# A graph layer and a mixture of experts on one core: a rolled head, early loads, and two power operations on GpSimd

## The diff under test

The parameter `EARLY` goes from 5 to 4, which makes the first part 57 slots and the second 78. The straight head of the expert loop becomes four straight steps, one straight block and one rolled loop for the 32 steps with a late entry, seven straight steps, and then the main loop. The entry to be stored is copied to a ring of four by DVE, since a rolled step can't name its place. GpSimd gathers three slots ahead in place of two, and gathers slot 2 before the last stores of the graph stage. The table is read four steps earlier in relation to the end (its first reading is told by group and not by the last step). The norm's two columns are raised by one operation, which DVE's residual waits for, and the variances' four by a second. The norm's sums move to another PSUM bank, and waits between them and the ranks go. Weights are loaded two a step. The gate's product at the start comes after the first transposes, and only one of four stores is preceded by a semaphore increment (`hold`).

```diff
-    EARLY = 5
+    EARLY = 4
+    STORED = GROUPS - 2
...
-        norm_ps = bank_s[:, 0:NT]
+        norm_ps = bank_m[:, 512 + 320:512 + 320 + NT]
...
-        LATE_FIRST = 1
-        LATE = (GROUPS - EARLY - 1) * GT * TOP_K
+        LATE_FIRST, LATE = 4, (GROUPS - STORED) * GT * TOP_K
         NAME_B = LATE_FIRST + LATE + 2
-        HEAD = NAME_B + 3
-        E_ROLL = (HEAD, HEAD + (SLOTS - 3 - HEAD) // UNROLL * UNROLL - 1)
+        MAIN = NAME_B + 5
+        MAIN_LAST = MAIN + (SLOTS - 4 - MAIN) // UNROLL * UNROLL - 1
+        SEGMENTS = ((0, LATE_FIRST - 1, False, False), (LATE_FIRST, LATE_FIRST + 3, False, True),
+                    (LATE_FIRST + 4, LATE_FIRST + LATE - 1, True, True),
+                    (LATE_FIRST + LATE, MAIN - 1, False, False), (MAIN, MAIN_LAST, True, False),
+                    (MAIN_LAST + 1, SLOTS, False, False))
...
-                while loaded < loads and pieces_until(k + 3) >= loaded * PER_LOAD - 1:
-                    load_raw(loaded)
-                    loaded += 1
+                for n in range(loaded, min(loads, loaded + 2)):
+                    load_raw(n)
+                loaded = min(loads, loaded + 2)
...
-                if i == 0:
+                if i % 4 == 0:
...
-                hold(pool, held_pool)
+                    hold(pool, held_pool)
...
+            def store_late(s):
+                q = s.place(4)
+                wait(pool, late_ready, (s - LATE_FIRST).value(2, 2))
+                hold(pool, held_pool)
+                pool.indirect_dma_start(table[:, :], bass.IndirectOffsetOnAxis(late_row[:, q:q + 1], 0),
+                                        late_entry[:, q], None).then_inc(late_stored, 16)
...
+            def powers(k):
+                if is_batch(k - 2):
+                    wait(pool, normsq_ready, k - 1)
+                    pool.tensor_tensor(pow_out[:, k % 2, 0:NT], pow_in[:, k % 2, 0:NT], half[:, 0:NT],
+                                       ALU.pow).then_inc(norminv_ready, 1)
+                wait(pool, var_ready, k + 1)
+                pool.tensor_tensor(pow_out[:, k % 2, NT:], pow_in[:, k % 2, NT:], half[:, NT:],
+                                   ALU.pow).then_inc(pow_ready, 1)
...
-                wait(pool, normsq_ready, min(BATCHES, k - 1))
-                wait(pool, var_ready, k + 1)
-                pool.tensor_tensor(pow_out[:, k % 2], pow_in[:, k % 2], half[:, :], ALU.pow).then_inc(pow_ready, 1)
...
-                if k == LAST_STEP - 3:
+                powers(k)
+                store_group(k, 1)
+                if k == ROUTE + EARLY * GROUP + 4:
                     name_slots(SA, 0, range(EARLY))
...
+            gather(Index(2))
+            powers(LAST_STEP)
+            store_group(LAST_STEP, 0)
+            store_group(LAST_STEP, 1)
...
-                if (s + 2).within(SLOTS):
-                    gather(s + 2)
+            def expert_step(s, late):
+                if (s + 3).within(SLOTS):
+                    gather(s + 3)
                 if (s - 1).within(SLOTS):
                     add(s - 1)
-                if s.i is None and 0 <= s.base - LATE_FIRST < LATE:
-                    g, i = divmod(s.base - LATE_FIRST, GT * TOP_K)
-                    store_entry(EARLY + 1 + g, i)
+                if late:
+                    store_late(s)
...
                 if is_batch(m):
-                    wait(dve, pow_ready, k + 1)
+                    wait(dve, norminv_ready, m + 1)
...
+            def late_no(s):
+                i = s - LATE_FIRST
+                dve.tensor_copy(late_row[:, s.place(4):s.place(4) + 1], row_flat[:, bass.ds(i.value(), 1)]) \
+                    .then_inc(late_ready, 1)
+                dve.tensor_copy(late_entry[:, s.place(4)], entry_flat[:, bass.ds(i.value(2), 2)]) \
+                    .then_inc(late_ready, 1)
...
-            def prefix(g, batches):
-                wait(pe, normsq_ready, batches)
+            def prefix(g):
...
-                    if j == GROUP - 1 and 0 <= g < GROUPS - 2:
-                        pe.wait_ge(free_ready, g + 2)
...
-                if k == LAST_STEP - 2:
-                    pe.wait_ge(normsq_ready, m + 1)
+                if k == ROUTE + EARLY * GROUP + 6:
+                    pe.wait_ge(free_ready, EARLY + 2)
                     by_row(SA, 0)
```

More of the change, by code:

```diff
@@ L51, in is_step, with slot_steps @@
         return self.i is None and self.base == n
[L54 to L62, removed]
+def slot_steps(eng, segments, body):
+    for first, last, rolled, late in segments:
+        if rolled:
+            with eng.Fori(0, (last - first + 1) // UNROLL) as i:
+                for u in range(UNROLL):
+                    body(Index(first + u, i, UNROLL), late)
+        else:
+            for k in range(first, last + 1):
+                body(Index(k), late)
 def wait(eng, sem, count):
@@ L229, in graph_and_experts @@
         first_free, start_row = kept(E), kept(E)
-        entry = kept(2 * TOP_K * GT * 2).rearrange("p (q k t c) -> p q k t c", q=2, k=TOP_K, c=2)
-        row_u = kept(2 * TOP_K * GT, U32).rearrange("p (q k t) -> p q k t", q=2, k=TOP_K)
+        entry_flat = kept(2 * TOP_K * GT * 2)
+        entry = entry_flat.rearrange("p (q k t c) -> p q k t c", q=2, k=TOP_K, c=2)
+        row_flat = kept(2 * TOP_K * GT, U32)
+        row_u = row_flat.rearrange("p (q k t) -> p q k t", q=2, k=TOP_K)
+        spare = Area(by_slot_at + SLOTS // 8 * 8 * 4 + ALIGN, 3 * ALIGN)
+        late_entry, late_row = spare("late_entry", [P, 4, 2]), spare("late_row", [P, 4], U32)
+        assert spare.at <= by_slot_at + P * 2 * 4
         pad_id, slot_no = kept(1), kept(2)
@@ L331, in graph_and_experts @@
         normsq_ready = sem("normsq_ready")
+        norminv_ready = sem("norminv_ready")
         pow_ready = sem("pow_ready")
@@ L366, in graph_and_experts @@
         id_ready = sem("id_ready")
-        entries_stored = sems("entries_stored", GROUPS)
+        entries_stored = sems("entries_stored", STORED)
+        late_ready = sem("late_ready")
+        late_stored = sem("late_stored")
         plan = sem("plan")
@@ L450, in graph_and_experts @@
         ROUTE = GROUP + 3
-        LATE_FIRST = 1
-        LATE = (GROUPS - EARLY - 1) * GT * TOP_K
+        LATE_FIRST, LATE = 4, (GROUPS - STORED) * GT * TOP_K
         NAME_B = LATE_FIRST + LATE + 2
-        HEAD = NAME_B + 3
-        E_ROLL = (HEAD, HEAD + (SLOTS - 3 - HEAD) // UNROLL * UNROLL - 1)
-        assert NAME_B + 6 < SA
+        MAIN = NAME_B + 5
[4 more added lines that the diff above has]
+                    (MAIN_LAST + 1, SLOTS, False, False))
+        assert LATE % UNROLL == 0 and MAIN + 3 < SA and MAIN_LAST + 4 < SLOTS
         def expert_steps(eng, body):
-            steps(eng, 0, SLOTS, *E_ROLL, UNROLL, body)
+            slot_steps(eng, SEGMENTS, body)
         block = ctx.enter_context(nc.Block())
@@ L589, in name_slots @@
                     pool.wait_ge(entries_stored[g], 16 * TOP_K * GT)
+                if half_no:
+                    pool.wait_ge(late_stored, 16 * LATE)
                 hold(pool, held_pool)
@@ L599, in gather @@
                 wait(pool, xgt_done, (s - 1).value())
-                rows = EARLY_BATCHES * NODES if s.i is None and s.base <= NAME_B else TOKENS + P
+                rows = EARLY_BATCHES * NODES if s.base < MAIN else TOKENS + P
                 hold(pool, held_pool)
@@ L614, in add, with store_group @@
                                         y[:, q, :], None, compute_op=ALU.add).then_inc(y_added, 16)
-            for k in range(LAST_STEP + 1):
+            def powers(k):
[6 more added lines that the diff above has]
+                                   ALU.pow).then_inc(pow_ready, 1)
+            def store_group(k, part):
                 g, j = divmod(k - ROUTE - GROUP, GROUP)
-                storing = 0 <= g <= EARLY
                 each = GT * TOP_K // GROUP
-                if storing:
-                    for i in range(each // 2):
+                if 0 <= g < STORED:
+                    for i in range(part * each // 2, (part + 1) * each // 2):
                         store_entry(g, j * each + i)
+            for k in range(LAST_STEP):
+                store_group(k, 0)
                 if k == 0:
@@ L625, in _ @@
                     pool.wait_ge(consts_made, 7)
-                wait(pool, normsq_ready, min(BATCHES, k - 1))
-                wait(pool, var_ready, k + 1)
-                pool.tensor_tensor(pow_out[:, k % 2], pow_in[:, k % 2], half[:, :], ALU.pow).then_inc(pow_ready, 1)
-                if storing:
-                    for i in range(each // 2, each):
-                        store_entry(g, j * each + i)
-                if k == LAST_STEP - 3:
+                powers(k)
+                store_group(k, 1)
+                if k == ROUTE + EARLY * GROUP + 4:
                     name_slots(SA, 0, range(EARLY))
@@ L641, in _ @@
                     gather(Index(1))
[L643 to L647, removed]
-                if (s + 2).within(SLOTS):
```

(101 more changed lines are left out.)

## The computation

```python
# layer 1, on the layer norm of x
q, k, v = n @ Wq.T, n @ Wk.T, n @ Wv.T
rel = adj.T * (q @ k.T)
rel = rel / norm(rel, axis=2)
x = x + rel @ v
# layer 2, on the layer norm of x
logits = xt @ Wg + bg
top_vals, top_idx = top_k(logits, 2)
top_probs = softmax(top_vals)
for w1, w3, w2, g in experts:          # 8 experts, hidden size 512
    h = silu(xt @ w1) * (xt @ w3)
    y = y + g[:, None] * (h @ w2)
x = x + y
```

## The kernel as it stood

| | us |
|---|---|
| time, median of 3 (lowest to highest) | 991.59 (988.23 to 993.78) |
| profiled execution, time | 992.36 |
| profiled execution, span | 990.6 |
| PE busy | 914.3 (92%) |
| DVE busy | 492.8 (50%) |
| ACT busy | 435.8 (44%) |
| POOL busy | 538.4 (54%) |
| mean clock granted to TensorE | 0.98 of full speed |

### Its profile

The page is one execution under the profiler, slowest core; times in us unless marked ns, Lnnn a source line. Parts: engine busy times, 40 slices in busy tenths (PEclk is TensorE's granted clock), DMA queues, the critical chain, the costliest instruction groups (busy, mean ns, idle before and its releaser), DMA issues.

```text
span 990.6 us, 21001 instructions
## 1 busy us (share of the span) xinstructions
PE 914.3 (92%) x5826; PEld 810.2 (82%) x5827; DVE 492.8 (50%) x1507; ACT 435.8 (44%) x975; POOL 538.4 (54%) x455
## 2 busy tenths in 40 slices
PE   6999999998639989998999999999999999999994
PEld 6999898887627777777788888888888888888884
DVE  4898888888563433333333433344333343334431
ACT  3667565665353333333334344343344334334332
POOL 2215677676645656666555555555555555555552
PEclk9999999999779999999999999999999999999998
DMA  5455879784452444444433333333333333333332
GB/s 171 128 172 127 148 143 143 148 151 99 106 107 34 48 49 44 49 49 45 53 51 59 53 53 53 53 53 53 55 58 56 51 55 53 53 53 54 55 56 27
DMA packets 67160, 76.01 MB, mean 77 GB/s; under 512 B 11293, under 2 KB 58526, under 8 KB 67104
## 3 DMA queue, kind: packets, MB, share of 16 engines
q0 software_dynamic: 30480, 35.69, 25.3%
q1 hardware_dynamic: 36624, 39.61, 18.3%
HBM read 39.87 MB, written 35.40 MB: 76 GB/s over the span
## 4 chain that ended last, share of the span: by engine, by line
PE 53%; DMA 8%; issue 5%; POOL 3%; ACT 1%; DVE 0%; POOLq 0%
PE bank_r L1262 17%; PE bank_x L1262 14%; PE bank_g L1262 14%; DMA xg<-tokens,kept 7%; PE bank_v L1405 5%; PE bank_v L1388 3%; POOL table L580 2%; DMA out<-y,kept 1%; POOL out L612 1%; ACT y L800 1%; POOL xg L602 0%; POOL by_slot L591 0%; ACT L702 0%; DVE w_lo L835 0%; POOLq L75 0%
## 5 line engine op out<-in xcount | busy, mean ns | idle before, releaser
L612 POOL DMA_INDIRECT out<-y,kept x135 | 214.9, 1592 | 269.0 <-ACT y L800 169.3
L1225 DVE TENSOR_TENSOR ht_lo<-bank_v,ht_hi 128x512 fp32r<-128x512 f32 x135 | 93.3, 691 | 220.8 <-ACT ht_hi L772 220.8
L1229 DVE TENSOR_TENSOR h<-bank_g,h 128x512 f32<-128x512 f32 x135 | 93.3, 691 | 181.8 <-PE bank_g L1262 181.3
L1262 PE MATMUL bank_r<-w_hi,ht_hi 128*128 x540 | 164.6, 305 | 12.7 <-issue 5.7
L602 POOL DMA_INDIRECT xg<-tokens,kept x135 | 133.6, 990 | 43.1 <-issue 38.0
L1262 PE MATMUL bank_r<-w_hi,ht_lo 128*128 x540 | 153.2, 284 | 0.0
L1262 PE MATMUL bank_r<-w_lo,ht_hi 128*128 x540 | 153.2, 284 | 0.0
L580 POOL DMA_INDIRECT table<-kept,kept x128 | 127.4, 996 | 38.8 <-issue 37.3
L800 ACT ACTIVATE y<-bank_r,kept 128x256 f32<-128x256 f32 x135 | 64.0, 474 | 178.8 <-DMA out<-y,kept 98.5
L776 ACT ACTIVATE h<-bank_x 128x512 f32<-128x512 f32 x135 | 80.7, 598 | 95.4 <-PE bank_x L1262 95.4
L1262 PEld LDWEIGHTS bank_r<-w_hi,ht_hi 128*128 128x128 f32 x540 | 103.4, 191 | 18.2 <-issue 18.0
(11 more groups left out here) (161 smaller groups left out, 1868.5 us busy)
## 6 DMA issues: line engine op xcount, KB each, us to landing
x_in<-in_x SPq DMA_DIRECT2D x32, 256.0 KB, 6.6
up_raw<-in_w SPq DMA_DIRECT2D x16, 512.0 KB, 6.9
out<-x SPq DMA_DIRECT2D x32, 256.0 KB, 6.7
tokens<-xn SPq DMA_DIRECT2D x32, 256.0 KB
w_raw<-in_w SPq DMA_DIRECT2D x8, 512.0 KB, 7.4
xg<-tokens,kept POOLq DMA_INDIRECT x135, 2.8
out<-y,kept POOLq DMA_INDIRECT x135
table<-kept,kept POOLq DMA_INDIRECT x128, 6.1
```

Of the source, the lines that this page charges most:

```text
L612: pool.indirect_dma_start(out[:, :], bass.IndirectOffsetOnAxis(scatter_id[:, s.place(4):s.place(4) + 1], 0), y[:, q, :], None, compute_op= ...
L1225: dve.tensor_tensor(ht_lo[:, :, :], ht_ps, ht_hi[:, :, :], ALU.subtract).then_inc(htlo_ready, 1)
L1229: dve.tensor_tensor(h[:, :], up3_ps[:, :], h[:, :], ALU.mult).then_inc(h_ready, 1)
L1262: mm = pe.matmul(out_ps, left[a], right[b], start=(first_k and i == 0), stop=(last_k and i == 2))
```

## Timing with the edit

Run time went down by 4.8%.

The new kernel takes 942.93 us (median of 4 runs, 941.55 to 950.0) where the old one takes 992.68 us (988.23 to 993.88): 49.75 us less, a ratio of 0.9522 (95% interval 0.9473 to 0.9571). The profiled execution of the new kernel is its slowest, 950.0 us with a span of 948.3 us. It holds a pause of 5.5 us that is told at the end.

The account below looks back on a forecast made before the run. It took the main loop as bound by TensorE, untouched by the change, and the steps ahead of it by waits through GpSimd's add, store and gather. 991.6 - 23 - 10 - 2 gave about 956 us, between 937 and 973.

Parts of the forecast that it names:

- 23 us in the head of the expert stage: Steps ahead of the main loop: earlier gathers give up to 0.76 us in 38 steps, 29 us, less some 6 us.
- 10 us at the passage to it: Passage to the experts: TensorE's 6.5 us wait for the table goes, plus 4 us of the other 15.6 us.
- 2 us at the start: Start of the kernel: moving the gate's product back gives about 2 us.
- nothing for the split of the power operation: GpSimd in the graph stage: the split costs an issue gap, VectorE is released earlier; no time counted, the open term.
- The step of the prediction that read it from the chain of waits: Old head: waits run through GpSimd's add, table store and gather; a gather one step earlier lands before TensorE wants it.
- the 6 us that the prediction kept back: Expert head: some 6 us of 29 us stay lost to the table's second reading and two more VectorE copies a step.
- the way to a slower kernel: Graph stage: each power operation costs 1.6 us, GpSimd paces 24 steps, 46 us more, near 1002 us; slower had chance 0.07.
- the dropped semaphore increments would give back an issue gap: GpSimd's stores: dropping increments offsets the issue gap that the split adds; a store had 0.30 us of issue before it.
- 4 us of the 15.6 us: Passage to the experts: of TensorE's waits for gathers (10.3 us) and the last weights (5.3 us), 4 us go.
- the one it named against a larger gain: Passage: the last weights still stand behind the last group's routing, whose buffers wait for group 5's stores; only 4 us counted.
- The table's early reading: Passage to the experts: TensorE's 6.5 us wait for the table's first reading goes, since the table is read earlier.

## Review

### Why the prediction was right, and where it missed

The prediction was 956 us (937 to 973), from 23 us in the head of the expert stage, 10 us at the passage to it, 2 us at the start and nothing for the split of the power operation. Measured were 942.93 us, 13 us below the likeliest value and inside the range. That the sum came so near is in part luck: one of its terms was not there, and larger gains that it had put at nothing made up for it.

**The main cause: GpSimd's gather stands a step earlier.** Put alone into the old kernel, it took 998.86 us to 975.73 us, 23.1 us less; taken out of the new kernel, it brought 943.09 to 944.54 us back to 968.47 us, 24 to 25 us. That is about half of the 49.75 us. The step of the prediction that read it from the chain of waits held in mechanism and size: in the old head a result's add, then its table store, then the gather that TensorE wants next stand behind each other on one queue, and TensorE waits for the landing. With the gather fetching a slot further ahead, the head ran 308 matmuls in 50 us in place of 268, the loop's own pace. Neither the rolled code (the same kernel with the head straight: 943.09 us) nor the early loads (paced again: 944.54 us) has a part in it. The profile charges GpSimd 0.99 us for a gather; in the chains of the slow heads 3.7 to 5.4 us pass from its issue to its landing. The Trainium skill, Perfetto Trace Analysis, section "DMA Instruction — SWDGE (GPSIMD)", says that the profiled interval of such an instruction ends when the descriptors are written and not when the data have moved; the two numbers agree with that. In the profiled executions the whole expert stage, from its first result to the end, fell by 28 us, from 689.8 to 661.8 us. By that the 6 us that the prediction kept back for the second reading of the table and for VectorE's extra copies were too many: one step of 5.7 us among those of 4.85 us is nearly all that is left.

**The split was sized at nothing and gave 4 to 6 us.** The prediction said that VectorE would be released earlier and counted no time for it. With one operation of six columns put back, the new kernel took 948.93 us against 943.09 to 944.54 us. In the profiled executions the difference is larger: from the first to the last batch the graph stage took 231.4 us with the one operation and 222.3 us with two. VectorE's residual needs only the norm's two columns, but it stood 7.1 us in 11 steps of a 105 us stretch waiting for all six, and everything behind it on its queue stood too: the graph stage's routing steps were 7.3 us and are 7.0 us. The Trainium skill, PSUM — Partial Sum Buffer, section "Engine vs sequencer instructions", calls the queues of ScalarE, VectorE and GpSimd strict FIFO; that fits the trace, where VectorE's next operations begin only after the wait. The operations take 0.75 and 1.15 us, 1.90 us together, so the way to a slower kernel, two full 1.6 us, did not occur. Also wrong was that the dropped semaphore increments would give back an issue gap: it was 0.29 us a store before and after.

**The passage gave nothing back beyond the table's wait.** The prediction counted 4 us of the 15.6 us that TensorE waited for gathers and the last weights. These waits became 19.1 us, and the passage, from the last batch of the graph stage to the first expert result, grew from 32.6 us to 36.8 us. The reason is in part the one it named against a larger gain: the last weights stand behind the routing of the last group, whose buffers wait for the last stores. The new kernel's chain of waits (start us, us, what):

```profile
266.80 1.06 POOL table L594
268.17 10.38 DMA table<-kept,kept
279.32 1.28 ACT L734
280.96 1.05 ACT w_hi L714
282.04 1.24 DVE w_lo L867
283.50 2.92 PE bank_r L1320 x12
```

The last store into the table, issued at 268.17 us, lands 10.38 us later; then come a table load of ScalarE, the weights' high part, their low part, and TensorE's twelve products in 2.92 us where the loop's take 1.44 us. TensorE had stood idle for 11.5 us before them, and the clock granted from 283 to 290 us is 0.53 of full speed, near the lower of its two levels, 1.2 GHz in place of 2.4. A second store ends at nearly the same time. ScalarE waits for one of normalized tokens before it can go on to the last weights (start us, us, instruction, idle before):

```profile
278.15 1.04 ACT L714 CAST w_hi<-w_raw 128x1024 fp32r<-128x1024 f32 x1 [6.21 <-DMA tokens<-xn]
```

With the gathers as late as before, the passage was as long (35.8 us against 35.1 us with the gathers early and the head straight): there ScalarE waits until 270.23 us for TensorE's transposes of a late gather, and no longer for that store. So an earlier gather only moves the wait to the stores. The term of 4 us was the wrong one.

**The table's early reading: right in size, not in place.** Counted at 6.5 us, TensorE's wait. With the reading late again the new kernel took 948.23 us against 941.49 us of a new kernel that reads early, 6.7 us more. But the graph stage ended 9.45 us later, more than the wait: in the old kernel, too, the step with it took 15.7 us in place of 6.6 us, as the matmuls behind it ran at a granted clock of 0.53 (259 to 268 us). At the first expert result 0.9 us of this was left. By the profiled spans, which differ by 4.0 us, most of the rest came at the second reading of the table, where one expert step took 7.98 us in place of 5.31 us. So the number came out right, but not by the wait that was counted.

**Where the rest lies, and what stays open.** Gather, split and table make 34 to 38 us by their single runs. The waits between norm and ranks, put back, cost nothing that shows (941.49 us), the loads and the rolled code nothing either. The profiled executions account for more. From the old kernel (span 990.6 us) to the new one with straight code (938.6 us), the first batch's mask product, VectorE's product with the adjacency matrix, comes 2.1 us earlier, close to the 2 us predicted for the start; the stretch from there to the last batch's is 24.2 us shorter, the passage 2.5 us longer, and the expert stage 28.2 us shorter. Of the 24.2 us, 9.1 us lie in the step that reads the table and some 9.0 us belong to the split. About 6 us are left, and the old kernel has three odd steps there, of 10.6, 8.7 and 9.4 us among those of 7.3 us. In each of them ScalarE waits for a store of normalized tokens, 3.35, 2.59 and 2.95 us; with a fourth wait of 1.96 us these make 10.85 us. The first two are in this row of the old kernel from 60 to 165 us (total us, times, longest):

```profile
ACT xn L689 <- DMA tokens<-xn: 5.9, 2, 3.4
```

None of the seven profiles of kernels that load the weights two a step has such a wait in the graph stage. The new kernel with the loads paced as before has four, 2.9 us together; its time is no longer (944.54 us), and its first mask product comes at 17.93 us in place of 19.59 us. So the early loads cost time at the start and go with shorter waits later. That 2.9 us and not 10.85 us come back with the old pacing says that another part of the change shares in it; no run shows which.

### What to carry to other kernels

When a tuned loop reaches its engine's pace and the steps ahead of it don't, follow the chain of waits once round in the slow steps. If it passes through a queue that carries results out and inputs in, move the input's issue one step ahead of the result that it stands behind, before touching code size or load order. Here an operation that computes for two readers was better cut where the earlier reader's part ends, since the in-order queue of that reader waits for it; the cut cost 0.3 us of GpSimd and gave VectorE 0.65 us a step. A wait that shows in a trace may cost nothing when a later one absorbs it: of 9.45 us put into the end of the graph stage by the late reading of the table, 0.9 us arrived behind the passage.

### What the runs showed of the hardware that was not expected

GpSimd's power operation on 128 partitions takes 0.75 us for two columns, 1.15 us for four and 1.60 us for six: about 0.2 us a column and 0.35 us fixed, an estimate from these three means.

An indirect add to the output costs GpSimd 1.59 us, an indirect gather or store 0.99 us, of the same or fewer bytes.

In the first profiled execution of the new kernel three engines stood still while GpSimd went on storing: ScalarE from 142.74 to 148.90 us, VectorE from 144.02 to 149.51 us, TensorE from 145.96 to 150.26 us. The chain of waits there:

```profile
144.02 5.50 issue
149.51 0.70 DVE xt_lo L1169
150.26 2.93 PE bank_g L1320 x12
```

"Issue" means that the profile shows nothing that was waited for. For ScalarE, which stops first and whose result VectorE needs next, it gives 6.16 us ended by "remote". The twelve products after the pause take 2.93 us, where they otherwise take 1.43 us, and the clock granted from 150 to 153 us is 0.50. The execution took 950.0 us, the others of that kernel 941.55 to 944.96 us. In a later profile of the same kernel ScalarE stood still for 3.2 us in the same step, and the step took 8.4 us and not 12.2 us. What it is stays open.
